# Interleaved token tiles and interleaved FFN pieces in a perceiver block

**Profile.** How to read it: one execution, slowest core, us unless ns; L and a number is a source line. 1 busy time by engine, 2 the same in 40 slices (tenths; PEclk the granted TensorE clock), 3 DMA queues, 4 the chain that set the end, 5 groups by cost and what they waited for, 6 DMA issues and landing times.

```text
span 139.6 us, 2621 instructions
## 1 busy us (share of the span) xinstructions
PE 126.0 (90%) x992; PEld 97.5 (70%) x994; DVE 89.2 (64%) x184; ACT 65.4 (47%) x133; POOL 50.5 (36%) x54
## 2 busy tenths in 40 slices
PE   6389999999878999999769999999989989999990
PEld 2078999899878857888568997986567542446460
DVE  1545557999999987999984624733496352633231
ACT  4026658875777318777762592343524511220011
POOL 6206872546642630788844484001330030000000
PEclk9969999999999999999986999999999999999999
DMA  3999997294891000000022899999999410000002
GB/s 65 307 353 386 337 403 297 90 401 137 282 371 80 0 5 0 0 0 0 27 102 103 221 216 348 410 406 408 408 408 406 187 47 5 0 0 0 5 0 75
DMA packets 8654, 25.46 MB, mean 182 GB/s; under 512 B 1602, under 2 KB 4035, under 8 KB 7619
## 3 DMA queue, kind: packets, MB, share of 16 engines
q1 hardware_dynamic: 8306, 25.04, 49.9%
q10 hardware_dynamic: 272, 0.26, 0.5%
q0 software_dynamic: 64, 0.00, 0.4%
HBM read 25.04 MB, written 0.26 MB: 181 GB/s over the span
## 4 chain that ended last, share of the span: by engine, by line
PE 54%; DVE 30%; issue 6%; ACT 4%; DMA 3%; POOL 1%; DVEq 0%
PE psum L388 11%; DVE scores L1063 9%; PE psum L535 8%; DVE xaT L1038 8%; PE psum L732 5%; PE psum L752 5%; DVE tL L987 3%; DMA x_sb<-in_x 3%; PE psum L393 3%; PE psum L567 3%; PE psum L556 2%; PE psum L630 2%; PE psum L422 2%; PE psum L473 2%; PE psum L470 2%
## 5 line engine op out<-in xcount | busy, mean ns | idle before, releaser
L320 POOL TENSOR_TENSOR cL<-raw_ctx,cH 128x1024 fp32r<-128x1024 f32 x8 | 17.5, 2189 | 19.1 <-ACT cH L811 19.1
L358 POOL TENSOR_TENSOR pL<-scores,pH 128x512 fp32r<-128x512 f32 x14 | 19.6, 1406 | 9.8 <-ACT pH L848 9.8
L1038 DVE TENSOR_TENSOR xaT<-xaT,scores 128x256 f32<-128x256 f32 x30 | 20.1, 728 | 2.5 <-ACT scores L827 2.5
L467 PE MATMUL psum<-gH,tH 128*128 128x256 f32 x64 | 18.9, 296 | 0.0
L470 PE MATMUL psum<-gH,tL 128*128 128x256 f32 x64 | 18.2, 284 | 0.6 <-DVE tL L987 0.6
L1063 DVE TENSOR_TENSOR scores<-scores,wide_a 128x512 f32<-128x512 f32 x16 | 18.3, 1175 | 0.1
L473 PE MATMUL psum<-gL,tH 128*128 128x256 f32 x64 | 18.3, 285 | 0.0
L313 POOL TENSOR_TENSOR root<-base,neg_half 128x1 f32<-128x1 f32 x12 | 6.7, 563 | 30.9 <-DVE base L1109 12.4
L827 ACT ACTIVATE scores<-psum 128x256 f32<-128x256 f32 x32 | 10.5, 385 | 8.9 <-PE psum L473 8.9
L535 PE MATMUL psum<-cH,pH 128*128 128x258 f32 x64 | 14.3, 306 | 0.3 <-ACT pH L848 0.3
L535 PE MATMUL psum<-cH,pL 128*128 128x258 f32 x64 | 14.1, 303 | 0.4 <-POOL pL L358 0.3
(11 more groups left out here) (157 smaller groups left out, 253.3 us busy)
## 6 DMA issues: line engine op xcount, KB each, us to landing
w_early<-in_L_ffn_w SPq DMA_DIRECT2D x5, 1024.0 KB, 7.1
raw_ctx<-in_ctx SPq DMA_DIRECT2D x8, 512.0 KB, 4.7
over_cH<-in_L_ffn_w SPq DMA_DIRECT2D x4, 1024.0 KB, 14.0
over_cL<-in_L_ffn_w SPq DMA_DIRECT2D x4, 1024.0 KB, 16.1
over_scores<-in_L_ffn_w SPq DMA_DIRECT2D x2, 1024.0 KB, 17.7
b_sb<-in_L_ffn_b SPq DMA_DIRECT2D x2, 512.0 KB
over_p<-in_L_ffn_w SPq DMA_DIRECT2D x1, 1024.0 KB, 19.7
wqkv_sb<-in_L_attn_w_qkv SPq DMA_DIRECT2D x1, 768.0 KB, 9.7
```

The source lines that it names most:

```text
L320: nc.gpsimd.tensor_tensor(cL[:, k], raw[:, k % RAW_RING], cH[:, k, :, 0:D].bitcast(F32), ALU.subtract).then_inc(cL_ready, 1)
L358: nc.gpsimd.tensor_tensor(pL[:, n % P_RING], scores[t][:, k], pH[:, n % P_RING].bitcast(F32), ALU.subtract).then_inc(pL_ready, 1)
L467: mm(dst, tH[:, k % T_RING, c, at], gH[:, c], start=(c == 0 and b == 2 * h), stop=False, skip_group_check=True)
L1038: V.tensor_tensor(top[:, t], top[:, t], blocks, ALU.max).then_inc(top_ready, 1)
```

**Starting point.**

- time, median of 3 (range): 140.83 us (140.59 to 140.85)
- span of the profiled execution: 139.6 us
- TensorE busy: 126.0 us (90%)
- VectorE busy: 89.2 us (64%)
- ScalarE busy: 65.4 us (47%)
- chain that ended last, share of TensorE / VectorE: 54% / 30%
- chain, first-layer line L732 / second-layer line L752: 5% / 5%

**Task.**

```python
x = x + cross_attention(layernorm(x), ctx)          # 4096 keys, softmax
x = x + self_attention(layernorm(x))                # groups of 64 tokens, 16 heads, causal
# FFN, on x_flat (256 x 256):
x_attn = layernorm(x_flat) @ attn_w + attn_b + x_flat
g = x_attn.reshape(2, 8, 16, 256)                   # micro, expert, token, width
h = gelu(einsum('metd,edf->metf', g, w1) + b1)      # 256 -> 1024
y = einsum('metf,efd->metd', h, w2) + b2            # 1024 -> 256
x = x + gelu(y @ next_w + next_b)
```

**Change tried.** The tiles hold other tokens: tile t holds rows 64t to 64t+63 of either micro-batch (64+64 rows), so that it has experts 4t to 4t+3 of both; the groups of 64 tokens of the self-attention stay whole. The load of x and the store of the result become two transfers of 64 partitions where one of 128 stood. Group 0 of the FFN then waits for tile 0 alone (`xaT_ready`, g + 1), and its four first-layer pieces stand between the steps of tile 1's attention in place of the zero products. The order on TensorE, ScalarE and VectorE changes with it, the output product of tile 0 (`finish(0)`) comes before the second layer of group 1, the PSUM banks of the FFN are dealt out anew, and the early space holds four first-layer blocks and one second-layer block. The transposes of `x_attn` write the columns in the order of experts, and the copy to `xaT` is contiguous.

```diff
-    W1_EARLY = 5
+    W1_EARLY = 4
+        w2_early = sbuf("w2_early", [P, SLOT])
...
+        late_loads = [("w2", 1), ("w2", 2), ("w2", 3), ("w1", 4), ("w1", 5), ("w1", 6), ("w1", 7),
+                      ("w2", 4), ("w2", 5), ("w2", 6), ("w2", 7)]
...
-            sp.dma_start(x_sb[:], x[0].rearrange("(t p) d -> p t d", p=P)).then_inc(ld_x, 16)
+            tiled = x[0].rearrange("(m t r) d -> m r t d", m=MICRO, t=TT)
+            for m in range(MICRO):
+                sp.dma_start(x_sb[m * MR:(m + 1) * MR], tiled[m]).then_inc(ld_x, 16)
...
             for t in range(TT):
                 sp.wait_ge(out_ready, t + 1)
-                sp.dma_start(out[0, t * P:(t + 1) * P, :], xres[:, t, :]).then_inc(stored, 16)
+                for m in range(MICRO):
+                    at = m * P + t * MR
+                    sp.dma_start(out[0, at:at + MR, :], xres[m * MR:(m + 1) * MR, t, :]).then_inc(stored, 16)
...
             shift_v(1)
+            x_attn(0)
             turn_a(1, 0)
-            x_attn(0)
             turn_a(1, 1)
-            self_values(1, 0)
-            self_values(1, 1)
             turn_xa(0)
-            warm(bank[4], 3)
-            turn_yn(1)
-            warm(bank[4], 3)
-            project_y(1)
-            warm(bank[4], 3)
-            turn_x2(1)
-            warm(bank[4], 2)
-            x_attn(1)
-            warm(bank[4], 4)
-            turn_xa(1)
...
+                if h == 0 and dc == 0:
+                    pe.wait_ge(xaT_ready, g + 1)
...
+            self_values(1, 0)
+            self_values(1, 1)
+            first(0, 0, 0)
+            turn_yn(1)
+            first(0, 0, 1)
+            project_y(1)
+            first(0, 1, 0)
+            turn_x2(1)
+            first(0, 1, 1)
+            x_attn(1)
             turn_h(0, 0)
-            first(1, 0)
+            turn_xa(1)
+            second(0, 0)
             turn_h(0, 1)
-            first(1, 1)
-            second(0, 0)
+            first(1, 0, 0)
+            first(1, 0, 1)
+            second(0, 1)
+            first(1, 1, 0)
+            first(1, 1, 1)
+            turn_y(0)
+            next_bias(0)
             turn_h(1, 0)
-            second(0, 1)
+            finish(0)
+            second(1, 0)
             turn_h(1, 1)
-            second(1, 0)
-            turn_y(0)
             second(1, 1)
-            next_bias(0)
             turn_y(1)
             next_bias(1)
+            finish(1)
...
             add_self(0)
             shift_scores(1, 0)
+            norm_h0(0)
             shift_scores(1, 1)
-            norm_h0(0)
             keep_v(1)
             add_h0(0)
-            divide_y(1)
-            add_self(1)
             keep_xa(0)
...
             dve.wait_ge(ld_late, 16 * N_LATE)
+            divide_y(1)
             bias1(0)
+            add_self(1)
+            norm_h0(1)
             bias1(1)
+            add_h0(1)
             keep_h(0)
+            keep_xa(1)
+            keep_h(1)
             bias1(2)
-            keep_h(1)
+            bias2(0)
             bias1(3)
+            keep_y(0)
             keep_h(2)
+            add_out(0)
             keep_h(3)
-            bias2(0)
-            keep_y(0)
             bias2(1)
             keep_y(1)
-            for t in range(TT):
-                dve.wait_ge(fin_gelu, t + 1)
-                V.tensor_tensor(xres[:, t], xres[:, t], rows[:, t], ALU.add).then_inc(out_ready, 1)
+            add_out(1)
```

More of the change, by code:

```diff
@@ L38, in perceiver_block @@
     EGN = E // EG
+    MR = P // MICRO
     HALF = 512
@@ L149, in perceiver_block @@
                   (over_cL[:, 3], 8), (over_scores1[:, 1], 8), (over_p[:, 0:SLOT], 8)]
-        W1_LATE = E - W1_EARLY
+        late_loads = [("w2", 1), ("w2", 2), ("w2", 3), ("w1", 4), ("w1", 5), ("w1", 6), ("w1", 7),
+                      ("w2", 4), ("w2", 5), ("w2", 6), ("w2", 7)]
         def w1_of(e):
-            return w1_early[:, e] if e < W1_EARLY else places[e - W1_EARLY][0]
+            return w1_early[:, e] if e < W1_EARLY else places[late_loads.index(("w1", e))][0]
         def w2_of(e):
-            return places[W1_LATE + e][0].rearrange("p (h b d) -> p h b d", h=FH, b=FB)
+            home = w2_early[:] if e == 0 else places[late_loads.index(("w2", e))][0]
+            return home.rearrange("p (h b d) -> p h b d", h=FH, b=FB)
         psum = whole.enter_context(nc.psum_tensor("psum", [P, 8, 512], F32))
@@ L174, in perceiver_block @@
         x2_bank, xa_bank, xaT_bank = [bank[5], bank[2]], [bank[4], bank[3]], [bank[5], bank[2]]
-        f1_bank = [bank[4], bank[7], bank[0], bank[1]]
-        hT_bank = [bank[2], bank[5], bank[4], bank[7]]
-        f2_bank, yT_bank, fin_bank = [bank[6], bank[3]], [bank[0], bank[1]], [bank[2], bank[5]]
+        f1_bank = [bank[4], bank[6], bank[3], bank[0]]
+        hT_bank = [bank[5], bank[4], bank[2], bank[1]]
+        f2_bank, yT_bank, fin_bank = [bank[7], bank[6]], [bank[5], bank[3]], [bank[4], bank[0]]
         ld_x, ld_wk, ld_wq, ld_bq, ld_bk, ld_bv, ld_small, ld_rest, ld_nextb, ld_late, stored = (
@@ L254, in load_w1, with load_w2 @@
                 sp.dma_start(w1_of(e), w1[e].rearrange("(p c) f -> p (c f)", c=DC)).then_inc(ld_w1[e], 16)
-            sp.dma_start(x_sb[:], x[0].rearrange("(t p) d -> p t d", p=P)).then_inc(ld_x, 16)
+            def load_w2(e):
+                sp.dma_start(w2_of(e), w2[e].rearrange("(h p b) d -> p h b d", h=FH, b=FB)).then_inc(ld_w2[e], 16)
+            tiled = x[0].rearrange("(m t r) d -> m r t d", m=MICRO, t=TT)
+            for m in range(MICRO):
+                sp.dma_start(x_sb[m * MR:(m + 1) * MR], tiled[m]).then_inc(ld_x, 16)
             sp.dma_start(wk_sb, halves(xWk)).then_inc(ld_wk, 16)
@@ L273, in _ @@
                 load_w1(e)
+            load_w2(0)
             sp.wait_ge(pL_ready, NC - DVE_LOW)
@@ L285, in _ @@
                 sp.wait_ge(pv_done, NC + used)
-                if n < W1_LATE:
-                    load_w1(W1_EARLY + n)
-                else:
-                    e = n - W1_LATE
-                    sp.dma_start(w2_of(e), w2[e].rearrange("(h p b) d -> p h b d", h=FH, b=FB)).then_inc(ld_w2[e], 16)
+                which, e = late_loads[n]
+                if which == "w1":
+                    load_w1(e)
+                else:
+                    load_w2(e)
             for t in range(TT):
                 sp.wait_ge(out_ready, t + 1)
-                sp.dma_start(out[0, t * P:(t + 1) * P, :], xres[:, t, :]).then_inc(stored, 16)
-            sp.wait_ge(stored, 16 * TT)
+                for m in range(MICRO):
+                    at = m * P + t * MR
+                    sp.dma_start(out[0, at:at + MR, :], xres[m * MR:(m + 1) * MR, t, :]).then_inc(stored, 16)
+            sp.wait_ge(stored, 16 * TT * MICRO)
         @block.gpsimd
@@ L658, in turn_xa @@
                 for dc in range(DC):
-                    last = transpose(xaT_bank[t][:, dc * P:(dc + 1) * P], rows[:, t, dc:D:DC])
+                    by_expert = xaT_bank[t][:, dc * P:(dc + 1) * P].rearrange("p (j m i) -> p m j i", m=MICRO, i=TPE)
+                    last = transpose(by_expert, rows[:, t, dc:D:DC])
                 last.then_inc(xaT_done, 1)
@@ L704, in _, with first @@
             shift_v(1)
+            x_attn(0)
             turn_a(1, 0)
-            x_attn(0)
             turn_a(1, 1)
-            self_values(1, 0)
-            self_values(1, 1)
             turn_xa(0)
-            warm(bank[4], 3)
-            turn_yn(1)
-            warm(bank[4], 3)
-            project_y(1)
-            warm(bank[4], 3)
-            turn_x2(1)
-            warm(bank[4], 2)
-            x_attn(1)
-            warm(bank[4], 4)
-            turn_xa(1)
-            def first(g, h):
-                n = g * FH + h
[L725 to L735, removed]
+            def first(g, h, dc):
+                n = g * FH + h
+                if h == 0 and dc == 0:
+                    pe.wait_ge(xaT_ready, g + 1)
+                for j in range(EG):
+                    e = g * EG + j
+                    if h == 0 and dc == 0:
+                        pe.wait_ge(ld_w1[e], 16)
+                    last = mm(f1_bank[n][j * QUAD:(j + 1) * QUAD, :], xaT[:, dc, e * QUAD:(e + 1) * QUAD],
+                              w1_of(e)[:, dc * DFF + h * HALF:dc * DFF + (h + 1) * HALF],
+                              start=(dc == 0), stop=(dc == DC - 1))
+                if dc == DC - 1:
+                    last.then_inc(f1_done, 1)
             def turn_h(g, h):
@@ L767, in next_bias, with finish @@
                 mm(fin_bank[t][:, 0:D], ones_row[0:1, :], nextb_sb[0:1, :], start=True, stop=False)
-            first(0, 0)
-            first(0, 1)
-            turn_h(0, 0)
-            first(1, 0)
-            turn_h(0, 1)
-            first(1, 1)
-            second(0, 0)
-            turn_h(1, 0)
-            second(0, 1)
-            turn_h(1, 1)
-            second(1, 0)
-            turn_y(0)
-            second(1, 1)
-            next_bias(0)
-            turn_y(1)
```

(70 more changed lines are left out.)

**Estimate beforehand.** The prediction took TensorE to bound the chain from the end of tile 2's attention: 4.1 - 0.7 - 1.2 - 1.2 + 1.0 = 2.0 us less, 1.8 to 1.9 after split transfers, giving 138.9 us, range 137.9 to 140.0.

**Outcome.** Change in run time: +1.4%.

The changed kernel took 142.71 us (median of 4, 141.87 to 143.66) against 140.72 us (140.59 to 140.85) before: ratio 1.0143, 95% interval 1.0077 to 1.0209. It is slower by about 2.0 us, where 138.9 us was forecast. The profiled execution has a span of 141.9 us against 139.6 us.

What follows compares the result with a forecast made beforehand.

Steps and rivals of the forecast that it cites:

- the term of 0.1 us for the load: Head of the chain: loading x in two halves should cost about 0.1 us in issue.
- The term of 0.1 us for the store: End of the chain: storing the result in two halves should cost about 0.1 us in issue.
- strongest way to slower: Split transfers run one after the other, adding half the load's 4.0 us and a store's 1.7: 142.5 us; slower had 0.08.
- The attention values of tile 1: Tile 1's attention: values 0.7 us later, behind tile 0's last sum, its VectorE addition and one more norm.
- the tail behind the last second-layer block: End of the kernel: shrinks by only about 1.0 us, because only tile 1 is then left.
- the last of these blocks: Last second-layer FFN block: waits about 0.75 us for the copy, standing right behind its transposition.
- the dense stretch: Values to last second-layer block: 4.1 us fillable, less 1.2 of copy waits and 1.2 of work from the tail.
- A first-layer piece: FFN first layer on TensorE: about 0.91 us a piece, 3.64 us in four, filling time before the first FFN matmul.

**Why the prediction was wrong.**

**The main cause.** The kernel is slower because the load of x, the first transfer of the chain, was split into two transfers (here of 64 partitions each). The unchanged kernel with nothing but that split took 142.73 us against 140.67 (ratio 1.0133), as much as the whole change (142.71 us, ratio 1.0143); the changed kernel with x in one transfer, on the rows of before, took 139.44 us (ratio 0.9941). In the profiled execution x is complete at 8.11 us instead of 4.83, the softmax of the cross-attention starts 2.79 us late, and the later stages carry that along.

**The step that failed.** The forecast put "the two halves of the x load, at the head of the chain, and of the stores at its end" at "about 0.1 us each in issue". That took two halves to cost what one whole costs, plus a short issue. Measured, in the profiles with x split by partitions: the halves' issues took 0.60 to 0.76 us each where the whole x took 0.44; the second half starts 0.76 to 0.82 us after the first and, with the load of Wq beside it, landed 4.2 to 6.5 us later, so x was complete at 5.8 to 8.1 us instead of 4.83. So the term of 0.1 us for the load measured 2.8 us in the changed kernel's profile. The term of 0.1 us for the store measured 0.85 us: two stores of 64 KB keep the span open for 3.35 us behind the last addition, where one of 128 KB took 2.50, and 2.52 us with the one store put back.

**The other side was named, and its sum came close by luck.** The forecast gave as strongest way to slower that the split transfers run one after the other, half of the load's 4.0 us and a whole store's 1.7 us on top, 142.5 us; 142.71 was measured. It got too small a chance (0.08). Its two terms missed in opposite directions: the load cost 2.8 us and not 2.0, the store 0.85 us and not 1.7. The Trainium skill ("DMA: Bandwidth & Descriptors", section "Rules for kernel authors") says that two transfers to disjoint partition halves serialize, because both use the same DMA engines, and that one transfer of 128 partitions is to be used. The traces agree with the order: in the four profiles with x split by partitions the first half landed 2.7 to 3.5 us after its issue at 0.80 us, the second 1.6 to 3.8 us later.

**What was missed behind it.** The forecast looked at the split transfers alone, not at what is issued behind them. SyncE issues x, the key weights (Wk) and the context one after the other, and the context's first chunk has almost no slack: before the change it was issued at 1.80 us, took 6.4 us to land (8.20 us), and TensorE began its transposes at 8.26 us:

```profile
1.80 1.48 SPq L250 DMA_DIRECT2D raw_ctx<-in_ctx  x3
```

```profile
8.26 1.92 PE L388 MATMUL psum<-ident,raw_ctx 128*128 128x128 f32 x8
```

With x split by tiles on all 128 partitions, the kernel was still 1.1% slower (0.35% to 1.87%), about as much as with the split by partitions (1.33%). So a second issue at the head costs in both shapes that were run; that the halves of 64 partitions cost more than two transfers of 128 partitions is not shown by the times. In the one profile of that run, its longest execution, x itself was in time (statistics at 4.61 us) and the chain led to the context's chunk, issued 0.38 us later than before, which landed at 9.56 us; that this is the loss of the other executions too is likely, but not shown.

**What doesn't explain it alone.** GpSimd's small bias loads run on the DMA engines while x lands. With them held back until x had landed, the second half took 4.24 us, where it took 6.51 us in the changed kernel's profile and 4.25 us in that of the unchanged kernel with the split, both with them in front; the kernel took 142.26 us, of which about 0.9 us, as an estimate, is the price of holding them back (the normalization of x took that much longer), so most of the loss stays. How late x and the context are differs from profile to profile, and the times of the unchanged kernel with the split range from 141.52 to 144.33 us; what decides that is open, and so is how the loss is shared between x and the context from one execution to the next.

**What was right.** The attention values of tile 1, which the new order puts behind more of tile 0's work, were forecast 0.7 us later, and the stage up to their end grew by 0.65; the tail behind the last second-layer block was to shrink by 1.0 us and shrank by 0.88; the last of these blocks was to wait 0.75 us for the copy of its transposed input and waited from 132.26 to 133.03 us. Together these stages gained 1.3 us, not 2.0: the dense stretch, from the values to the last second-layer block, shrank by 1.06 us instead of 1.7. A first-layer piece that stands alone takes 0.99 us and not the 0.91 of four in a row, which is 0.3 us over four pieces; the other 0.3 us were not traced. With both transfers whole again, on the rows of before, the last addition ends 1.42 us earlier than in the kernel before (135.68 against 137.10 us), and the ratio is 0.9893 (0.9831 to 0.9956). So the mechanism of the gain was right; the transfers that the new tiling needed took it back.

**What to carry to other kernels.**

A transfer at the head of the chain is priced by its place in the queue and by the transfers behind it, not by its bytes alone (the same 256 KB of x in two transfers cost 1.1% to 1.3% in the kernel before): look in the trace at when each load of the head lands and what waits for it, and add no issue there without knowing the slack of the next load. Before tiles are laid out anew, ask which transfers lose their 128 partitions by it, above all the first and the last of the program. The gain in the dense stages was read off the profile to within 0.7 us; the two ends, which cost 3.59 us, need the same care.

**What the runs showed of the hardware.**

- Here a transfer to half the partitions took longer to issue on SyncE's queue than one to all of them: 0.60 to 0.76 us for 64 partitions and 128 KB of x against 0.38 to 0.41 us for 128 partitions and the same 128 KB, and 0.42 to 0.44 us for 128 partitions and 256 KB. The stores show it too: 0.47 us and more for 64 partitions, 0.35 to 0.36 us for 128. The issue behind the halves was longer as well: Wk, unchanged, took 0.59 to 0.60 us there and 0.45 us before.
- The first chunk of the context landed 4.8 us after its issue with GpSimd's bias loads held back, and 7.2 us after it with them running, both in the changed kernel, one execution each.
- TensorE's granted clock was at half for a while between about 72 and 79 us in five of the eight profiled executions, each of another variant of the kernel, and not in the other three. The stretch from the division of tile 0 to the addition of tile 1 took 23.4 to 23.8 us in the five and 22.21 us in the three, up to 1.6 us of a span. The profiles of two kernels are to be checked for it before their spans are compared.
